# Transformer layer on eight cores: reordering the transfers and the work of the first layer norm's stage

## The diff under test

All of it lies in the first stage and at its border to attention. x gets ten places of its own semaphores: six in memory that attention uses later for the probabilities and the outputs, and the four of before. SyncE sends x's tiles first, V's bias behind the second of them and the output projection's bias behind the last; GpSimd issues the weights of V and of Q and K only when the first tile of x has landed; the third Q-and-K weight goes out after the stage's squares. VectorE no longer waits for the biases at the start, and it adds V's bias three tiles behind the statistics. TensorE makes one block of Q or of K after every second tile in place of both after every fourth, one more V product lies in the loop over the tiles, and the last V product stands ahead of the bound row. The ones beside V are written in sixteen parts, one a tile.

```diff
@@ -237,6 +237,7 @@
     s_stg = sbuf("s_stg", 1024, BF16, "stg")
     s_small = sbuf("s_small", 640, F32, "small")
 
+    s_x0 = sbuf("s_x0", 6144, F32, "p")
     s_h = sbuf("s_h", 49152, BF16, "v")
     s_gu = sbuf("s_gu", 8192, BF16, "p")
     s_z = sbuf("s_z", 2048, F32, "q2")
@@ -281,6 +282,10 @@
 
     m_cst = sem("cst_in")
     m_bias = sem("bias_in")
+    m_bv = sem("bv_in")
+    m_bo = sem("bo_in")
+    m_xp = [sem("x_first_in%d" % i) for i in range(10)]
+    m_vo = sem("v_ones")
     m_xl = [sem("x_in%d" % i) for i in range(4)]
     m_xs = [sem("x1_stored%d" % i) for i in range(4)]
     m_yo = [sem("y_stored%d" % i) for i in range(4)]
@@ -383,6 +388,11 @@
     def x_at(j):
         return s_xs[:, 1024 * (j % 4):1024 * (j % 4 + 1)]
 
+    def x0_at(j):
+
+        k = j % 10
+        return s_x0[:, 1024 * k:1024 * (k + 1)] if k < 6 else s_xs[:, 1024 * (k - 6):1024 * (k - 5)]
+
     def xn_at(j):
         return s_xn[:, 1024 * (j % 2):1024 * (j % 2 + 1)]
 
@@ -492,31 +502,30 @@
             for i in range(4):
                 v_piece(0, j, i, j % 4)
 
-        def head_qk(si):
+        def head_qk(w, si):
             pe.wait_ge(m_xc, 4 * si + 4)
-            for w in ("q", "k"):
-                for i in range(4):
-                    qk_piece(w, 0, si, i, fbank())
-                n["f"] += 1
+            for i in range(4):
+                qk_piece(w, 0, si, i, fbank())
+            n["f"] += 1
 
         pe.wait_ge(m_cst, 16)
         for j in range(NJ):
             head_t(j)
-            if 1 <= j <= 12:
+            if 1 <= j <= 13:
                 head_v(j - 1)
-            if j % 4 == 0 and j > 0:
-                head_qk(j // 4 - 1)
-        head_qk(3)
-        head_v(12)
+            if j >= 5 and j % 2 == 1:
+                head_qk("qk"[j // 2 % 2], j // 4 - 1)
+        head_qk("q", 3)
+        head_qk("k", 3)
+        head_v(13)
         norms("q", 0, fbank())
         n["f"] += 1
-        head_v(13)
+        head_v(14)
         norms("k", 0, fbank())
         n["f"] += 1
-        head_v(14)
+        head_v(15)
         bound_row(0, fbank())
         n["f"] += 1
-        head_v(15)
         bound_bias(0, fbank())
         n["f"] += 1
 
@@ -550,6 +559,7 @@
                     pe.wait_ge(m_mk, DIAG_NO[u])
                 if u in GROUP_BEGIN:
                     pe.wait_ge(m_ve, VE0 if c < 4 else 2 * VE0)
+                    pe.wait_ge(m_vo, NJ)
                 for i in range(2):
                     if u in GROUP_BEGIN and g > 0:
                         pe.wait_ge(m_oc, 2 * g - 1 + i)
@@ -648,13 +658,11 @@
         act.dma_start(s_cst[:], dCst).then_inc(m_cst, 16)
         act.dma_start(bq, dBq).then_inc(m_bias, 16)
         act.dma_start(bk, dBk).then_inc(m_bias, 16)
-        act.dma_start(s_bv[:], dBv).then_inc(m_bias, 16)
-        act.dma_start(s_bo[:], dBo).then_inc(m_bias, 16)
 
         def qk0_out(w, si, k):
             act.wait_ge(m_qp, k + 1)
             if k == 0:
-                act.wait_ge(m_bias, 64)
+                act.wait_ge(m_bias, 32)
             dst = (q_at if w == "q" else k_at)(0)[:, 512 * si:512 * (si + 1)]
             act.activation(dst, bank(6 + k % 2), AF.Identity,
                            bias=(bq if w == "q" else bk)[:, 0:1], scale=1.0).then_inc(m_q0, 1)
@@ -664,16 +672,15 @@
                 act.wait_ge(m_rs, t + 1)
                 if t >= 2:
                     act.wait_ge(m_xt, t - 1)
-                act.activation(xn_at(t), x_at(t), AF.Identity, bias=lncell(t, 2),
+                act.activation(xn_at(t), x0_at(t), AF.Identity, bias=lncell(t, 2),
                                scale=lncell(t, 1)).then_inc(m_xn, 1)
             if t >= 1:
                 j = t - 1
                 act.wait_ge(m_xt, j + 1)
                 act.copy(xt_tile(j), bank(4 + j % 2).bitcast(BF16)[:, 0:1024].rearrange(
                     "p (c n) -> p c n", c=ND)).then_inc(m_xc, 1)
-                if j % 4 == 0 and j > 0:
-                    qk0_out("q", j // 4 - 1, 2 * (j // 4) - 2)
-                    qk0_out("k", j // 4 - 1, 2 * (j // 4) - 1)
+                if j >= 5 and j % 2 == 1:
+                    qk0_out("qk"[j // 2 % 2], j // 4 - 1, (j - 5) // 2)
         qk0_out("q", 3, 6)
         qk0_out("k", 3, 7)
 
@@ -695,6 +702,8 @@
                 act.wait_ge(m_sc, u + 1)
                 if u >= 4:
                     act.wait_ge(m_av, u - 3)
+                if u == 0:
+                    act.wait_ge(m_xn, NJ)
                 if u % PER_PAIR == 0:
                     act.wait_ge(m_nb, c + 1)
                 src = two(2 * (u % 2)).rearrange("p (i n) -> p i n", i=2)[:, :, 0:w]
@@ -726,7 +735,7 @@
 
         for j in range(NJ):
             act.wait_ge(m_rs, 2 * NJ + j + 1)
-            act.wait_ge(m_xl[j % 4], 16 * (8 + j // 4 + 1))
+            act.wait_ge(m_xl[j % 4], 16 * (4 + j // 4 + 1))
             act.activation(x_at(j), x_at(j), AF.Identity, bias=lncell(j, 2),
                            scale=1.0).then_inc(m_tb, 1)
 
@@ -779,27 +788,24 @@
             return 6 + fills[0] % 2
 
         v.memset(mhalf, -0.5).then_inc(m_ones, 1)
-        v.wait_ge(m_bias, 64)
         for t in range(NJ):
-            v.wait_ge(m_xl[t % 4], 16 * (t // 4 + 1))
+            v.wait_ge(m_xp[t % 10], 16 * (t // 10 + 1))
             if t >= 4:
                 v.wait_ge(m_rs, t - 3)
-            stats(x_at(t), t)
-            if t >= 2 and t <= 12:
-                if t == 2:
-                    v.wait_ge(m_ones, 2)
-                v_out(0, t - 2, (t - 2) % 4)
-        v_out(0, 11, 3)
-        v_out(0, 12, 0)
+            stats(x0_at(t), t)
+            if t >= 3:
+                if t == 3:
+                    v.wait_ge(m_bv, 16)
+                v_out(0, t - 3, (t - 3) % 4)
+        v_out(0, 13, 1)
         norm_max("q", 0)
         fills[0] += 1
-        v_out(0, 13, 1)
+        v_out(0, 14, 2)
         norm_max("k", 0)
         fills[0] += 1
-        v_out(0, 14, 2)
+        v_out(0, 15, 3)
         bound_max(0)
         fills[0] += 1
-        v_out(0, 15, 3)
         bound_out(0)
         fills[0] += 1
 
@@ -866,6 +872,8 @@
                     v.wait_ge(m_op, 2 * j + h + 1)
                     if j >= 2 and h == 0:
                         v.wait_ge(m_x1, j - 1)
+                    if j == 0 and h == 0:
+                        v.wait_ge(m_bo, 16)
                     v.tensor_tensor(z_at(j)[:, 512 * h:512 * (h + 1)], bank(bk_),
                                     s_bo[:, 512 * h:512 * (h + 1)], ALU.add).then_inc(m_ze, 1)
             elif ev[0] == "lnz":
@@ -877,7 +885,7 @@
 
                 j = ev[1]
                 v.wait_ge(m_rs, NJ + j + 1)
-                v.wait_ge(m_xl[j % 4], 16 * (4 + j // 4 + 1))
+                v.wait_ge(m_xl[j % 4], 16 * (j // 4 + 1))
                 v.scalar_tensor_tensor(x_at(j), z_at(j), lncell(j, 1), x_at(j), ALU.mult,
                                        ALU.add).then_inc(m_x1, 1)
                 for h in range(2):
@@ -945,23 +953,24 @@
             g.dma_start(s_wdt[n["wd"]][:], dWd[n["wd"]]).then_inc(m_wd, 16)
             n["wd"] += 1
 
+        g.wait_ge(m_xp[0], 16)
         g.dma_start(s_wv[:], dWv[0]).then_inc(m_wv, 16)
         wqk_load(0)
-        g.memset(s_v[:].rearrange("p (a n) -> p a n", n=192)[:, :, 64:128], 1.0).then_inc(m_ones, 1)
-        g.wait_ge(m_ones, 2)
+        g.wait_ge(m_ones, 1)
         for j in range(NJ):
             g.wait_ge(m_var, j + 1)
             if j >= 4:
                 g.wait_ge(m_xn, j - 3)
             step(g.tensor_copy(mx1[:, j:j + 1], mean_at(j)))
             rsigma(j, lncell(j, 1), var_at(j), mean_at(j), EPS, lncell(j, 2), m_rs)
-            if j == 4:
+            g.memset(s_v[:, 1536 * j:1536 * (j + 1)].rearrange("p (a n) -> p a n", n=192)[:, :, 64:128],
+                     1.0).then_inc(m_vo, 1)
+            if j == 12:
                 wqk_load(1)
-            if j == 8:
-                wqk_load(2)
         for si in range(NB):
             square("q", 0, si, si == 0)
             square("k", 0, si, False)
+        wqk_load(2)
         g.wait_ge(m_vp, NJ)
         g.dma_start(s_wv[:], dWv[1]).then_inc(m_wv, 16)
         wqk_load(3)
@@ -1031,9 +1040,12 @@
 
     def sp_prog(sp):
         for j in range(NJ):
-            if j >= 4:
-                sp.wait_ge(m_xn, j - 3)
-            sp.dma_start(x_at(j), dX[128 * j:128 * (j + 1), :]).then_inc(m_xl[j % 4], 16)
+            if j >= 10:
+                sp.wait_ge(m_xn, j - 9)
+            sp.dma_start(x0_at(j), dX[128 * j:128 * (j + 1), :]).then_inc(m_xp[j % 10], 16)
+            if j == 1:
+                sp.dma_start(s_bv[:], dBv).then_inc(m_bv, 16)
+        sp.dma_start(s_bo[:], dBo).then_inc(m_bo, 16)
 
         def x_again(j):
             if j >= 4:
```

## The computation

```python
def _layernorm(x, axis=-1, eps=1e-5):
    m = jnp.mean(x, axis=axis, keepdims=True)
    v = jnp.var(x, axis=axis, keepdims=True)
    return (x - m) / jnp.sqrt(v + eps)

def _L0_attn_ref(X, Wq, bq, Wk, bk, Wv, bv, Wo, bo):      # 16 heads of 64, D = 1024
    q = _split_heads(X @ Wq + bq)
    k = _split_heads(X @ Wk + bk)
    v = _split_heads(X @ Wv + bv)
    scores = jnp.einsum('bhqd,bhkd->bhqk', q, k) / jnp.sqrt(jnp.float32(HEAD_DIM))
    scores = jnp.where(causal[None, None], scores, jnp.float32(-jnp.inf))
    attn = jax.nn.softmax(scores, axis=-1)
    out = jnp.einsum('bhqk,bhkd->bhqd', attn, v)
    return out.transpose(0, 2, 1, 3).reshape(b, s, d) @ Wo + bo

def _L0_ffn_ref(x, w_gate, w_up, w_down):                 # hidden 3072, int weights / 127
    gate = jnp.einsum('bsd,hd->bsh', x, wg)
    up = jnp.einsum('bsd,hd->bsh', x, wu)
    return jnp.einsum('bsh,dh->bsd', jax.nn.silu(gate) * up, wd)

x = x + _layernorm(_L0_attn_ref(_layernorm(x), ...))      # x: (8, 2048, 1024) float32
x = x + _layernorm(_L0_ffn_ref(_layernorm(x), ...))
```

## Baseline

| what | before |
|---|---|
| median of 3 runs | 1178.18 us (1175.69 to 1179.07) |
| the profiled execution: time, span of its slowest core | 1177.35 us, 1175.8 us |
| share of the span: PE, ACT, DVE, POOL | 88%, 39%, 37%, 17% |
| PE busy in 0 to 30, 30 to 110 us | 0, 59.1 us |
| share of the DMA engines in 0 to 10, 10 to 20, 20 to 30 us | 0.68, 0.97, 0.41 |
| granted TensorE clock in 30:40, 40:50, 60:70, 80:90, 90:100 us | 1.00, 0.83, 0.83, 0.83, 0.77 |
| ScalarE in the stage: normalized tile, transposed copy, Q or K block | 1242, 1000, 686 to 689 ns each |
| VectorE in the stage: statistics, the two halves of V's bias | 679 ns x2 + 209 ns, 422 + 414 ns a tile |
| GpSimd in the stage: four small operations a tile, one memset of V's ones | 1.2 us a tile, 6951 ns |

### Its profile

One profiled execution on the slowest core, in us unless ns is written; L12 is line 12 of the kernel. 1 busy time (PEld: TensorE's weight loads), 2 busy tenths in 40 slices (PEclk: granted clock), 3 DMA queues, 4 the chain that ended last, 5 costly groups with the idle time before them and its releaser, 6 DMA issues.

```text
span 1175.8 us, 16071 instructions; the slowest of 8 cores (1164.8 to 1175.8 us)
## 1 busy us (share of the span) xinstructions
PE 1029.4 (88%) x4952; PEld 415.6 (35%) x4952; DVE 433.1 (37%) x793; ACT 461.9 (39%) x522; POOL 196.2 (17%) x354
## 2 busy tenths in 40 slices
PE   0677989889898988887965899999999999999997
PEld 0333323232222222221332444444444444444443
DVE  1343445353534443442775851212121212222222
ACT  0544766665666868676522352111111111010111
POOL 3224202121111211110323321000000000011011
PEclk9988999999999999998988999999999999999999
DMA  7440311101012201103147437333333231023331
GB/s 166 126 126 13 60 28 30 28 20 38 20 38 55 38 20 37 29 11 100 46 134 167 156 97 165 62 54 54 56 67 66 46 54 19 22 104 108 108 108 54
DMA packets 36209, 80.26 MB, mean 68 GB/s; under 512 B 12896, under 2 KB 13024, under 8 KB 35872
## 3 DMA queue, kind: packets, MB, share of 16 engines
q0 software_dynamic: 9424, 27.27, 14.2%
q1 hardware_dynamic: 25984, 50.74, 13.3%
q10 hardware_dynamic: 720, 1.22, 0.3%
HBM read 89.43 MB, written 17.04 MB: 91 GB/s over the span
## 4 chain that ended last, share of the span: by engine, by line
PE 70%; DVE 9%; DMA 9%; issue 5%; ACT 5%; POOL 1%; SPq 1%; ACTq 0%; DVEq 0%; POOLq 0%
PE ps L641 14%; PE ps L624 14%; PE ps L617 13%; PE ps L558 8%; PE ps L439 7%; PE ps L539 5%; PE ps L427 4%; ACT s_p L702 3%; DMA s_xs<-x 3%; DVE s_oab L846 3%; PE ps L595 2%; DMA s_bo<-bor 2%; DVE s_q L860 2%; DMA den<-s_oab 1%; DMA s_r<-inv 1%
## 5 line engine op out<-in xcount | busy, mean ns | idle before, releaser
L702 ACT ACTIVATE s_p<-ps,s_small 128x1024 bf16<-128x1024 f32 (+1 forms) x320 | 308.1, 987 | 156.4 <-PE ps L539 151.8
L558 PE MATMUL ps<-s_p,s_v 128*128 128x512 bf16 (+3 forms) x640 | 182.4, 360 | 44.6 <-DVE s_oab L846 44.3
L624 PE MATMUL ps<-s_xt,s_gu 128*128 128x512 bf16 x768 | 183.0, 381 | 6.4 <-DVE s_h L896 6.4
L617 PE MATMUL ps<-s_xt,s_gu 128*128 128x512 bf16 x768 | 181.4, 379 | 0.0
L641 PE MATMUL ps<-s_wd,s_h 128*128 128x512 bf16 x768 | 165.9, 379 | 0.0
L896 DVE TENSOR_TENSOR s_h<-s_stg,ps 128x512 bf16<-128x512 bf16 x96 | 66.0, 688 | 247.3 <-PE ps L624 247.3
L723 ACT ACTIVATE s_stg<-ps 128x512 bf16<-128x512 f32 x96 | 57.3, 597 | 242.0 <-PE ps L617 242.0
L439 PE MATMUL ps<-s_xt,s_wqk 128*128 128x512 bf16 x512 | 144.3, 387 | 1.5 <-ACT s_xt L672 1.5
L539 PE MATMUL ps<-s_q,s_k 64*128 64x512 bf16 (+3 forms) x640 | 117.7, 363 | 8.3 <-ACT s_p L702 6.6
L624 PEld LDWEIGHTS ps<-s_xt,s_gu 128*128 128x128 bf16 x768 | 75.2, 98 | 98.6 <-issue 9.4
L641 PEld LDWEIGHTS ps<-s_wd,s_h 128*128 128x128 bf16 x768 | 75.1, 98 | 90.6
(11 more groups left out here) (63 smaller groups left out, 675.7 us busy)
## 6 DMA issues: line engine op xcount, KB each, us to landing
s_xs<-x SPq DMA_DIRECT2D x48, 512.0 KB, 4.2
s_gu<-wgu POOLq DMA_DIRECT2D x24, 512.0 KB, 5.9
s_r<-inv SPq DMA_DIRECT2D x64, 128.0 KB, 2.9
x<-s_xs SPq DMA_DIRECT2D x16, 512.0 KB, 2.9
y<-s_xs SPq DMA_DIRECT2D x16, 512.0 KB, 2.9
s_wd<-wd POOLq DMA_DIRECT2D x24, 256.0 KB, 6.6
s_wqk<-wqk POOLq DMA_DIRECT2D x8, 512.0 KB, 7.1
s_wv<-wv POOLq DMA_DIRECT2D x2, 1024.0 KB, 14.0
```

Of the source, the lines that this page charges most:

```text
L558: m = pe.matmul(bank(4 + i)[:, off:512], v_at(kt, c)[:, 64 * i:64 * i + 128], p_at(u)[:, 512 * i:512 * i + w], start=(u in GROUP_BEGIN), s ...
L617: m = pe.matmul(bank(bg), s_gu[:, 2048 * (hc % 4) + 128 * kc: 2048 * (hc % 4) + 128 * (kc + 1)], xt(si, kc, 0, 512), start=(kc == 0), stop ...
L624: m = pe.matmul(bank(bg + 1), s_gu[:, 2048 * (hc % 4) + 1024 + 128 * kc: 2048 * (hc % 4) + 1024 + 128 * (kc + 1)], xt(si, kc, 0, 512), sta ...
L702: act.activation(dst, src, AF.Exp, bias=nB[:, c:c + 1], scale=QSCALE).then_inc(m_ex, 1)
```

## On the chip

Change in run time: -2.6%.

| | before | after |
|---|---|---|
| median | 1177.68 us (4 runs, 1175.69 to 1179.07) | 1146.29 us (4 runs, 1145.39 to 1148.62) |
| ratio | | 0.9738, 95% interval 0.9717 to 0.9759 |
| V's first product, first exponential (slowest core) | 34.67, 113.56 us | 22.73, 83.84 us |
| first exponential, median of the eight cores | 113.0 us | 82.6 us |

31.4 us less. The first exponential, at which the stage hands over to attention, comes 30.5 us earlier over the cores, so all but about a microsecond of the gain is made ahead of it and handed through. In some executions the cores of one die show a lower granted clock and the time is some per cent longer; every ratio and interval leaves these out, while two medians of the experiments (1166.02 and 1155.09 us) count one each, which moves them by less than 0.7 us.

The account below looks back on a forecast made before the run. TensorE was taken as starved, by transfers, then by a loop through other engines. Start near 20 plus 64 (53 work, 8 waits, 3 chain) puts the first exponential at 84, 29 us earlier, less one or two: 1150 us, range 1140 to 1162.

Parts of the forecast that it names:

- The start: First stage's beginning: without the wait for the biases V's weights land near 20 us, taking 14 us from the start.
- The two terms: First transfers: x's first tile lands about 4.2 us after issue; V's weights, issued near 6, take 14.0, landing near 20.
- The loop: First stage: V's bias, statistics, GpSimd, ScalarE, transposes close every second tile; one tile further ahead, TensorE sets the pace.
- 8 of waits: TensorE in the first stage's loop: about half a microsecond of waiting a tile, 8 us beside 53 of work.
- the bound's chain: Stage's end: moving the last V product ahead of the bound's row exposes this short chain, about 3 us.
- this term: TensorE's work in the first stage at its own pace: V products, Q-and-K blocks and transposes, about 53 us.
- x's four places: First stage: x waiting for one of four places was named part of the delay; no separate size given.
- The feared other side: First stage: ten x tiles crowd V's weights, landing near 36; loop's round trip stays, chain adds 3: 1183 us; slower 0.02.
- the single blocks: First stage's loop: single Q or K blocks keep TensorE fed; no separate size given.
- The sum: First exponential near 20 + 64 = 84 us, 29 us earlier, handed through unchanged by attention's loop.
- contention: Taken off the 29 us gain at the first exponential: one or two microseconds.

## Review

### Why the prediction was right

**The main cause.** Two causes of nearly equal size make some three quarters of the gain of 31.4 us, and within the intervals they add. With the new order of the transfers alone the kernel before took 1166.0 us, 1.1% less; with nothing but the statistics run three tiles ahead of V's bias, in place of two, it took 1164.4, 1.2% less; with both 1155.1, 2.0% less (1.8 to 2.3). The whole change gave 2.6%. More than half of the rest was traced to the stage's end and not isolated further.

**The start.** The prediction said that the first statistics wait for a bias that only the output projection needs, and that V's first product would move from 34.67 to about 20 us. It moved to 22.73. The two terms were right in kind and somewhat small: the first tile of x took 6.18 us where 4.2, a median over all of x's transfers, was put in, and V's weights took 14.75 against 14.0. The 4.2 is a median over 48 transfers, of which 32 come in later stages, whereas at the start much is in flight together (a DMA share of 0.67 in the first 10 us and 1.03 in the next); the 14.0 is a median of two, and in the kernel before the one at the start took 16.7. That the order matters at all is seen in the output projection's bias: on ScalarE's queue it took 22.11 us, ending at 25.9, with V's weights and x's tiles under way on other queues; behind all of x's tiles, in the changed kernel, it took 10.6 and nothing waited for it at the start. The Trainium skill's page "DMA: Bandwidth & Descriptors", section "Issuing engines are not separate DMA queues", says the same in general, that transfers from all issuing engines run on the same 16 DMA engines and interleave; the trace agrees, with a DMA share of 0.97 from 10 to 20 us before the change.

**The loop.** The prediction said that a round over V's bias, statistics, GpSimd, ScalarE and the next product closes every second tile, and that the statistics one tile further ahead of the bias let TensorE set the pace: 53 us of work, 8 of waits, 3 for the bound's chain, 64 in all. It was 61.1: 53.5 busy and 7.6 idle, 1.8 of it in the bound's chain. So the mechanism was right and the waits were put some 3 us too high: in the loop TensorE waits about 0.5 us for two tiles, where 0.5 for each was forecast. The chain of waits shows why one tile suffices. With the new order of the transfers alone, and the statistics still two tiles ahead, the round that began with a V product of 1.90 us lasted 8.8 us (42.57 to 51.39), and the next, with a product of 2.91, 10.2 us (51.39 to 61.55). Over two tiles 8.8 is 4.4 a tile, more than the 3.4 at which the changed kernel runs (6.8 us for two tiles); over three it is 2.9, less. Putting the statistics back to two tiles ahead in the changed kernel cost 27 us (1172.9), though part of that is the stage's end, where the last statistics also had to wait.

**What the prediction left out: the clock.** It counted the loop in waits alone, and put all of TensorE's work at its fast pace, 53 us, without a reason for it. That came true (53.5), but the same matmuls had taken 60.45 before, so this term was right by luck. Of the 17.8 us by which the stretch from V's first product to the first exponential shrank, 7.0 are TensorE's busy time, 60.45 to 53.48 for 319 recorded matmuls each, as the granted clock rose from 0.89 to 1.00. In the starved rounds most V products that closed a round took 2.8 to 3.6 us; behind a pair of Q and K blocks, and in the changed kernel from its third product on, they took 1.7 to 1.9, though half a microsecond of waiting stood ahead of some. The slowest are about twice the fastest, as the two levels of 1.2 and 2.4 GHz are. In this loop the slow product is itself part of the round, so waits make the clock low and the low clock makes the round longer: 10.2 us with a product of 2.91 in it, 8.8 with one of 1.90. The Trainium skill's page "TensorE: Matmul & The Clock Gate", Part 1, puts it so: "the default state is throttled, and activity releases the throttle". The trace agrees: 0.77 or 0.83 in four of the six stretches of 10 us between 40 and 100 before, 1.00 in each from 20 to 80 after (its first product, which ended the long wait at the start, still took 3.58).

**A reason that didn't hold.** The prediction named x's four places as a part of the loop. The kernel before already spoke against it: between the first tile and the first exponential VectorE waited for V's products, and for no tile of x (what waited for what, us in all, times, longest):

```profile
DVE s_v L756 <- PE ps L427: 49.4, 13, 14.2
```

With four places put back into the changed kernel it took 1149.3 us, a ratio to before of 0.9752 (0.9734 to 0.9769) against 0.9738 (0.9717 to 0.9759) with ten, and its first exponential was no later. The Trainium skill's page "Perfetto Trace Analysis", section "Optimization Strategy", says that a gap which repeats on the engine that should be saturated can mean too little room for the next tile (buffer count, tile sizes); here it was the order in one engine's program. The feared other side, ten tiles crowding out V's weights, didn't come about either: with four places V's weights took within half a microsecond of the time with ten (14.53 and 14.75 us).

**The stage's end.** The new order of the transfers and the statistics three tiles ahead, without the rest of the change, left the first exponential 4.8 us later than the whole change (87.4 against 82.6, medians of the cores). The traces put this at the last tiles: three transposes with waits of 1.4 to 1.6 us and then a pair of Q and K blocks at the lower clock, 6.42 us, where the changed kernel has other products in between. How this splits between the single blocks, by which the prediction wanted to keep TensorE fed, and the V product in the loop was not measured. Pairs in place of single blocks, tried only with the statistics two tiles ahead, changed the time by no more than the intervals (1171.3 and 1172.9 us).

**The sum.** The first exponential was forecast at 84 and came at 83.84 on the slowest core. That it fits so well is luck: the start came 2.7 us later than forecast, the stretch behind it was 2.9 us shorter, and the two cancel. One or two microseconds were taken off the gain for contention behind it, and none were lost: 30.5 us earlier at that point over the cores, 31.4 us at the end.

### What to carry to other kernels

When an engine that should be busy waits in a regular rhythm, read one round of the chain row by row, count how many tiles the round serves, and divide: if round over tiles is more than the busy engine's own work on a tile, move one engine's program a tile further ahead before buying buffers. Look at the first wait of a kernel and ask whether anything in it is needed there. And price TensorE's waits at both of its clock levels when its own work is part of the loop, because closing the waits also brings the clock back; the traces here suggest filler work for a stage's last tiles for the same reason.

### What was not expected

- The clock's part in the gain, 7.0 of the 17.8 us in the loop.
- With the statistics two tiles ahead in the changed kernel, a pair of Q and K blocks (3.47 us) brought the next V product back to 1.90 us in a starved loop, where single blocks left 30 of 48 at 3.0 to 3.6; yet the totals, 1171.3 and 1172.9 us, hardly differ, since the stage's end took most of it back.
- With ten transfers asked for at once an x tile landed after 16.1 us in the median, where the median over all of x's transfers before was 4.2, and the time with four places (1149.3 us) shows no cost of it.
